# Two subtractions of phi on VectorE in place of GpSimd, in a fused attention and soft-mixture kernel

## What was changed

The low halves of the third and fourth chunk of phi are made by VectorE's function for them, which is there already, and no longer by GpSimd's, which goes. In VectorE's plan `phi2` stands behind `stats3` and `phi3` behind `norm1`. The rest of VectorE's order, though broken into lines anew, is the same, and so are the plans of TensorE and ScalarE.

```diff
 DVE_TEXT = """
-    stats0 phi0 norm0 wq xT0 stats1 phi1 stats2 stats3 rmsA norm1 rmsB diff1 norm2 rmsC diff2 xT1 split0 xT2 split1
-    norm3 diff3 stats4 D0 xT3 ...
+    stats0 phi0 norm0 wq xT0 stats1 phi1 stats2 stats3 phi2 rmsA norm1 phi3 rmsB diff1 norm2 rmsC diff2 xT1 split0 xT2
+    split1 norm3 diff3 stats4 D0 xT3 ...
 """
 POOL_TEXT = """
-    stats0 phi2 stats1 phi3 stats2 stats3 stats4 stats5 stats6 stats7
+    stats0 stats1 stats2 stats3 stats4 stats5 stats6 stats7
 """
...
-            def phi_low(c):
-                gp.wait_ge(phih_out, c + 1)
-                s = slice(c * CW, (c + 1) * CW)
-                nc.gpsimd.tensor_tensor(phi_l[:, s], phi_raw[:, s], phi_h[:, s].bitcast(F32), ALU.subtract).then_inc(phil_out[c], 1)
-
...
             for name, n in POOL_PLAN:
                 if name == "stats":
                     inverse_std(n)
-                if name == "phi":
-                    phi_low(n)
```

More of the change, by code:

```diff
@@ L88 @@
 DVE_TEXT = """
-    stats0 phi0 norm0 wq xT0 stats1 phi1 stats2 stats3 rmsA norm1 rmsB diff1 norm2 rmsC diff2 xT1 split0 xT2 split1
[L90 to L94, removed]
+    stats0 phi0 norm0 wq xT0 stats1 phi1 stats2 stats3 phi2 rmsA norm1 phi3 rmsB diff1 norm2 rmsC diff2 xT1 split0 xT2
+    split1 norm3 diff3 stats4 D0 xT3 stats5 norm4 diff4 stats6 norm5 D1 diff5 xT4 D2 D3 norm6 stats7 xT5 diff6 D4 D5
+    D6 norm7 xT6 diff7 D7 xT7 D8 D9 D10 own D11 D12 max1 D13 max2 D14 D15 D16 D17 D18 D19 D20 max3 D21 D22 Y0 low0 D23
+    low1 max4 D24 max5 D25 D26 max6 slots0 D27 D28 vnorm y0 D29 D30 D31 Y1 D32 D33 low2 D34 D35 max7 D36 D37 maxT D38
+    D39 low3 maxB D40 D41 sub0 sub1 sub2 D42 D43 D44 D45 slots1 D46 D47 low4 D48 D49 D50 y1 sub3 Y2 D51 D52 low5 Y3
+    D53 D54 D55 slots2 fin y2 low6 AOT low7 slots3 y3 proj out
 """
 POOL_TEXT = """
-    stats0 phi2 stats1 phi3 stats2 stats3 stats4 stats5 stats6 stats7
+    stats0 stats1 stats2 stats3 stats4 stats5 stats6 stats7
 """
```

## The program it belongs to

```python
xn = _layernorm(x)                                   # x: (8, 512, 128)
# attention: 16 heads of 8, q and k RMS-normed, y minus its part along v
qkv = xn @ w_qkv.T
attn = softmax(einsum('bhnd,bhmd->bhnm', q, k) * scale)
y = attn @ v;  y = y - sum(y * Vn) * Vn;  a = y @ w_proj.T
# feed-forward: 64 experts of 32 slots, 2048 slots in all
logits = einsum('bmd,dnp->bmnp', xn, phi)
dispatch = softmax(logits, axis=0)                   # over the 8 batch elements
combine = softmax(logits over all n*p, axis=-1)
slots = einsum('bmd,bmnp->bnpd', xn, dispatch)
y = einsum('bnpd,nde->bnpe', slots, W) + b
f = einsum('bnpd,bmnp->bmd', y, combine)
return x + a + f
```

## The kernel as it stood

| | before |
|---|---|
| time, median of 3 runs | 169.1 us (169.09 to 169.12) |
| the profiled execution's own time | 168.96 us |
| its span, slowest core | 167.2 us (cores 166.5 to 167.2) |
| granted TensorE clock, all cores | 1.00 |
| busy PE / DVE / ACT / POOL | 161.2 / 142.8 / 138.6 / 15.7 us |
| chain of waits, by engine | PE 91%, DVE 5%, ACT 1%, issue 1% |

### One profiled run, no edit

How to read it: one execution, slowest core, us unless ns; L and a number is a source line. 1 busy time by engine, 2 the same in 40 slices (tenths; PEclk the granted TensorE clock), 3 DMA queues, 4 the chain that set the end, 5 groups by cost and what they waited for, 6 DMA issues and landing times.

```text
span 167.2 us, 2856 instructions; the slowest of 8 cores (166.5 to 167.2 us)
## 1 busy us (share of the span) xinstructions
PE 161.2 (96%) x1024; PEld 119.5 (71%) x1024; DVE 142.8 (85%) x239; ACT 138.6 (83%) x154; POOL 15.7 (9%) x29
## 2 busy tenths in 40 slices
PE   6999799999999999999999999999999999999993
PEld 6978587755364576878887568667766858998992
DVE  1798999899995898999999799899999898994314
ACT  3249689999999999999998998998999899998000
POOL 4307900342200000000000000000000000000000
PEclk9999999999999999999999999999999999999999
DMA  5894740000008800000000520000002500000002
GB/s 149 224 304 159 165 70 0 0 0 4 2 0 255 237 14 0 2 0 0 0 0 4 169 82 4 0 2 0 0 0 39 216 0 4 0 0 4 2 0 63
DMA packets 5293, 9.09 MB, mean 54 GB/s; under 512 B 416, under 2 KB 3232, under 8 KB 4768
## 3 DMA queue, kind: packets, MB, share of 16 engines
q1 hardware_dynamic: 5280, 8.91, 18.6%
HBM read 8.65 MB, written 0.26 MB: 53 GB/s over the span
## 4 chain that ended last, share of the span: by engine, by line
PE 91%; DVE 5%; ACT 1%; issue 1%; POOL 0%; POOLq 0%
PE ring L272 17%; PE ring L274 15%; PE ring L273 15%; PE pvb L381 9%; PE ring L458 6%; PE ring L279 4%; PE ring L367 4%; PE pvb L458 2%; PE bank L413 2%; PE bank L400 2%; PE bank L304 2%; PE bank L402 2%; PE bank L401 2%; DVE work L693 1%; PE bank L391 1%; PE pvb L355 1%
## 5 line engine op out<-in xcount | busy, mean ns | idle before, releaser
L745 DVE SCALAR_TENSOR_TENSOR acc<-E,acc 128x1024 f32<-128x1024 f32 x48 | 58.1, 1222 | 2.4 <-ACT E L556 1.8
L556 ACT ACTIVATE E<-ring 128x1024 f32<-128x1024 f32 x56 | 56.2, 1035 | 4.0 <-PE ring L274 3.8
L272 PE MATMUL ring<-phi_h,xT_h 128*128 128x512 f32 x112 | 45.8, 409 | 0.0
L274 PE MATMUL ring<-phi_h,xT_l 128*128 128x512 f32 x112 | 43.8, 391 | 0.0
L273 PE MATMUL ring<-phi_l,xT_h 128*128 128x512 f32 x112 | 43.7, 390 | 0.0
L549 ACT ACTIVATE probs<-ring 128x1024 f32<-128x1024 f32 x32 | 31.6, 1060 | 0.7 <-PE ring L367 0.6
L272 PEld LDWEIGHTS ring<-phi_h,xT_h 128*128 128x128 f32 x112 | 21.0, 188 | 8.0 <-issue 1.9
L274 PEld LDWEIGHTS ring<-phi_h,xT_l 128*128 128x128 f32 x112 | 21.0, 188 | 4.6
L273 PEld LDWEIGHTS ring<-phi_l,xT_h 128*128 128x128 f32 x112 | 21.1, 188 | 3.7
L381 PE MATMUL pvb<-probs,V 128*32 128x512 f32 x128 | 16.6, 602 | 0.0
L458 PE MATMUL ring<-y,LT 128*128 128x129 f32 x96 | 13.2, 275 | 0.0
(11 more groups left out here) (124 smaller groups left out, 223.7 us busy)
## 6 DMA issues: line engine op xcount, KB each, us to landing
W_sb<-W SPq DMA_DIRECT2D x4, 1024.0 KB, 5.7
W_sb<-x_rest SPq DMA_DIRECT2D x7, 256.0 KB, 7.9
acc<-phi SPq DMA_DIRECT2D x4, 256.0 KB, 6.2
y<-b SPq DMA_DIRECT2D x4, 256.0 KB, 6.2
x<-x_own SPq DMA_DIRECT2D x1, 256.0 KB, 3.0
out<-x SPq DMA_DIRECT2D x4, 64.0 KB, 1.7
work<-wq_t SPq DMA_DIRECT2D x1, 192.0 KB, 4.8
wp<-wp_t SPq DMA_DIRECT2D x1, 64.0 KB, 7.7
```

The lines of the kernel that those rows point to most:

```text
L272: nc.tensor.matmul(dst, st_h, mv_h, start=True, stop=False)
L274: return nc.tensor.matmul(dst, st_l, mv_h, start=False, stop=True)
L556: nc.scalar.activation(E[:, d % E_RING, :], src, ACT.Exp).then_inc(ring_read, 1)
L745: nc.vector.scalar_tensor_tensor(out=dst, in0=E[:, d % E_RING, :], scalar=MOST, in1=dst, op0=ALU.min, op1=ALU.add).then_inc(sum_out, 1)
```

## Timing with the edit

Change in run time: -0.46%.

The changed kernel takes 168.28 us, the median of 6 runs (168.12 to 168.84), against 169.09 us before (169.04 to 169.26): 0.81 us less, a ratio of 0.9954 with a 95% interval of 0.9939 to 0.9969. All 8 cores were at full clock in both profiled executions (0.999 to 1.00).

A forecast was written before the change was run, and what follows sets the result against it. TensorE bounds the end, but VectorE's order up to dx sets the pace before it. Terms 0.32 + 0.66 - 0.82 - 0.92 = -0.76 us, blunted to 0.7 us, gave 168.4 us, range 168.05 to 168.85 us.

The forecast's parts named there:

- TensorE waits for dx: Ahead of the second batch's transposes TensorE idles 1.25 us until VectorE has made dx, so VectorE's order sets the pace.
- Two VectorE instructions are too long: L693 (2.04 against 1.22 us) and L697 (1.20 against 0.28 us), held up by GpSimd's subtractions; 0.82 and 0.92 us back.
- ended about one normal duration: L693 and L697 each ended about one normal duration after the GpSimd subtraction they ran under.
- The first subtraction fills an idle time: VectorE's first added subtraction starts inside L693's 0.53 us wait for ScalarE and puts L693 off by 0.32 us.
- the second costs 0.66 us: VectorE's second added subtraction lies wholly in the chain, between the second batch's normalization and the polish: 0.66 us.
- The sum, -0.76 us: Net shift of dx: 0.32 + 0.66 - 0.82 - 0.92 = -0.76 us, all of it reaching TensorE.
- The shift stays to the end: Behind dx the plans are unchanged and later engines start on what this hands them, so the gain stays.
- The allowance for blunting: From dx to the kernel's end the 0.76 us shift is perhaps blunted a little, to 0.7 us.
- The way to the other side: L693 and L697 are long for another reason: 0.98 us added, nothing back, 170.1 us; slower was given 0.07.

## Afterwards

### Why the prediction was right, and where its sizes were off

The main cause of the 0.81 us is that GpSimd's two subtractions of phi (128x512, 1.3 us each) each held up a VectorE instruction on the chain to dx, one by 0.82 us and one by 0.97 us, and the change ends this at the price of some 0.8 us of VectorE's own time. Here dx is the tile of differences that VectorE makes for the second batch element's tokens and that TensorE's transposes wait for. The first hold is shown by a pair of kernels: with the change made and GpSimd given two spare subtractions of the same size, the 128x1024 product took 2.32 us and the kernel 169.27 us; with spare additions and powers of 128x4 operands in the same places, 1.22 us and 168.28 us, the time of the changed kernel. In that pair the second subtraction fell under a reduction and held nothing. The second hold is shown by its old place: with the spare subtractions where the old ones had stood, the 128x128 scaling took 1.19 us again, and with only the fourth chunk moved to VectorE it fell from 1.20 to 0.23 us.

The forecast was 168.4 us in a range of 168.05 to 168.85 us, and 168.28 us was measured. The steps in turn:

- TensorE waits for dx, so VectorE's order up to dx sets the pace: right. On an undisturbed core dx starts 0.91 us earlier (0.98 us, counted from the second chunk's subtraction) and TensorE's wait fell from 1.25 to 0.28 us. Only 0.28 us more were to be had there.
- Two VectorE instructions are too long because GpSimd works on large operands under them, 0.82 and 0.92 us: right, with 0.82 and 0.97 measured. The normal time of the second was taken from another operation of the same shape (0.28 us); its own is 0.23 us. That both "ended about one normal duration" after GpSimd's subtraction was loosely read: in those rows the first ended 1.08 us after it and the second 0.08 us. Each of the two halves of the change freed its own instruction: with the third chunk alone on VectorE, the 128x1024 product took 1.22 us (2.04 before); with the fourth alone, the 128x128 scaling took 0.23 us (1.20 before).
- The first subtraction fills an idle time and puts the product off by 0.32 us, the second costs 0.66 us: 0.22 us (0.29 with the 0.07 us by which that core was late already) and 0.60 us were measured. An instruction's row is longer than the time until the next can start (17.63 to 18.23 us, where the row says 0.68 us), so a sum of rows overstates what one more costs.
- The sum, -0.76 us, was thus too small by about 0.2 us: 0.22 - 0.82 - 0.97 + 0.60 = -0.97.
- The shift stays to the end: right. The last output rows of that core came 0.89 us earlier. The allowance for blunting, 0.06 us, was of the right kind and too small: the time is that of the slowest core, and it moved by 0.81 us, while the fourth longest of the eight spans moved by 0.8 to 1.0 us. In the profiled execution one core got the first chunk of phi late and kept nothing of the gain, and another, late with a transfer of tokens, kept half. That the forecast came within 0.12 us is in part luck, as the sum and the allowance erred against each other.
- The way to the other side, 0.98 us added and nothing back: fell with the trace of the changed kernel, where both instructions turned short.

One condition the prediction passed over: the inverse standard deviations (`rstd`) of the second batch have to be ready earlier too. They were, because the same edit took the subtraction in front of them out of GpSimd's order. With an addition and a power of 128x4 operands put back in that old place, VectorE waited 0.65 us for `rstd`, and dx came 0.22 us earlier than before the change and not 0.98 us; but these took 2.65 us where the old subtraction took 1.29 us, so 0.65 us probably overstates what the old order would have cost. The edit does two things at once, and the second counts only where the first has been done.

What the prediction inferred is close to a rule of the Trainium skill, page "SBUF — State Buffer", section "Who interferes with whom": a VectorE operation with two inputs in SBUF, or a scaling or copy in its two-port mode, contends with a GpSimd instruction that reads SBUF, while a reduction does not. The traces agree as far as they go (no row shows the scaling's mode): the product with two inputs went from 1.22 to 2.04 or 2.32 us, the scaling from 0.23 to 1.20 us, and the reduction stayed at 1.22 us with a GpSimd subtraction beside it for all but its last 0.1 us.

### What to carry to other kernels

Where an instruction's row is far above that of the same operation and shape elsewhere, look at what GpSimd does under it: work "offloaded" to GpSimd for 1.3 us took 0.8 to 1.1 us from VectorE anyway, more than the 0.6 us that VectorE needs for it. If such work has to stay on GpSimd, put it under a VectorE reduction, where it cost nothing here. And when an engine is freed, ask what it will now wait for next: here a 128x4 result that had not been late in the kernel before.

### What the hardware showed that was not expected

- The reduction is not held at all (1.22 us with GpSimd's subtraction from 16.06 to 17.37 us beside it, reduction from 16.25 to 17.47 us); a second hold of about 1 us had been expected.
- The holding goes both ways. GpSimd's spare subtraction that began at 13.33 us, just behind VectorE's at 13.29 us, took 1.80 us in place of 1.3; the VectorE product behind it then took 2.32 us and ended 1.09 us after it. With the small spare work, GpSimd's power of 128x4 operands took 1.87 us under that product (1.86 us in the changed kernel, for `rstd`) and 1.01 to 1.27 us elsewhere.
- A GpSimd power that is long but has few elements held nothing: a power of 128x4 operands ran from 16.36 to 17.45 us over the 128x128 scaling (0.23 us) and four more (1.11 us together), both at their normal time. With the small work in the old places the power began at 16.62 us, 0.17 us ahead of the scaling, which still took 0.23 us. "SBUF — State Buffer" of the Trainium skill, section "SBUF: two separate sides", has the one that starts first keep the shared ports for the whole instruction; these rows differ from that for this power, and the measurement decides. Whether it is the few elements or the kind of operation that spares VectorE, and how the hold grows with the number of elements, was not tried.
